# Token-routed experts: weight splitting and four token groups in one unrolled block

**Trace summary.** How to read it: one execution, slowest core, us unless ns; L and a number is a source line. 1 busy time by engine, 2 the same in 40 slices (tenths; PEclk the granted TensorE clock), 3 DMA queues, 4 the chain that set the end, 5 groups by cost and what they waited for, 6 DMA issues and landing times. The chain is left out here.

```text
span 1272.9 us, 26581 instructions
## 1 busy us (share of the span) xinstructions
PE 1132.4 (89%) x9988; PEld 973.3 (76%) x9988; DVE 856.0 (67%) x2447; ACT 638.7 (50%) x1595; POOL 183.6 (14%) x220
## 2 busy tenths in 40 slices
PE   3999999999999974999979999836898898998787
PEld 2898899899889973888868888724777787776666
DVE  4777467557656748666546666569888888877442
ACT  4644444444444424433424243246688877876331
POOL 0422222132222211000000000120022201221100
PEclk9999999999999995999989999667879988888789
DMA  9010000000000002000000000210000000000034
GB/s 301 23 45 1 1 1 2 1 2 1 1 1 1 1 27 65 1 1 1 1 3 1 1 1 1 51 32 28 31 30 31 30 6 27 31 2 3 24 90 136
DMA packets 31150, 32.96 MB, mean 26 GB/s; under 512 B 9404, under 2 KB 26412, under 8 KB 31020
## 3 DMA queue, kind: packets, MB, share of 16 engines
q1 hardware_dynamic: 31020, 31.22, 8.0%
HBM read 29.04 MB, written 2.17 MB: 25 GB/s over the span
## 5 line engine op out<-in xcount | busy, mean ns | idle before, releaser
L1141 PE MATMUL b_ps<-ln_high,b_high 128*128 128x512 f32 x256 | 101.8, 398 | 28.2 <-PEq L60 21.3
L363 DVE TENSOR_TENSOR a_ps<-a_ps,causal 128x256 f32<-128x256 f32 x128 | 54.7, 427 | 100.4 <-PE a_ps L633 100.3
L1044 DVE TENSOR_TENSOR gate_up_raw<-gate_up_raw,b_ps 128x512 f32<-128x512 f32 x64 | 43.3, 686 | 92.8 <-PE b_ps L1141 60.8
L681 PE MATMUL a_ps<-a_wo_high,a_oT 128*128 128x256 f32 x512 | 101.7, 283 | 0.1
L1141 PE MATMUL b_ps<-ln_low,b_high 128*128 128x512 f32 x256 | 101.4, 396 | 0.0
L1141 PE MATMUL b_ps<-ln_high,b_low 128*128 128x512 f32 x256 | 101.4, 396 | 0.0
L1100 ACT ACTIVATE gate_up_raw<-b_ps 128x512 f32<-128x512 f32 x64 | 37.5, 599 | 122.1 <-PE b_ps L1141 122.0
L1168 PE MATMUL b_ps<-b_wd_high,b_mid 128*128 128x256 f32 x512 | 96.4, 283 | 0.0
L506 ACT ACTIVATE a_probs<-a_ps,a_negmax 128x128 f32<-128x128 f32 x128 | 47.1, 368 | 88.7 <-DVE a_negmax L369 79.4
L518 ACT CAST a_oT<-a_ps 128x512 fp32r<-128x512 f32 x64 | 37.6, 588 | 107.6 <-PE a_ps L659 107.6
L346 POOL TENSOR_TENSOR a_probs<-a_probs,a_inv 128x256 f32<-128x256 f32 x64 | 40.3, 629 | 339.6 <-DVE a_inv L383 339.6
(11 more groups left out here) (407 smaller groups left out, 3084.4 us busy)
## 6 DMA issues: line engine op xcount, KB each, us to landing
c_a_all<-a_scratch SPq DMA_DIRECT2D x8, 768.0 KB, 3.7
d_main<-in_D_main SPq DMA_DIRECT2D x14, 256.5 KB
x<-in_hidden SPq DMA_DIRECT2D x4, 512.0 KB, 10.7
a_raw<-in_A_q SPq DMA_DIRECT2D x4, 512.0 KB, 8.2
gate_up_raw<-in_A_o SPq DMA_DIRECT2D x1, 2048.0 KB, 14.1
gate_up_raw<-in_B_g SPq DMA_DIRECT2D x1, 2048.0 KB, 12.2
gate_up_raw<-in_B_u SPq DMA_DIRECT2D x1, 2048.0 KB, 8.4
b_wd<-in_B_d SPq DMA_DIRECT2D x1, 2048.0 KB, 8.5
```

What stands on the lines that cost most here:

```text
L363: nc.vector.tensor_tensor(diagonals, diagonals, r.causal[:].rearrange("p (o k) -> p o k", o=1).to_broadcast([P, 2, P]), ALU.add).then_inc( ...
L681: mm = nc.tensor.matmul(ps[:, out_bank(job), 0:HID], opart, wpart, start=(k == 0 and j == 0), stop=(k == QUARTER - 1 and j == len(passes) ...
L1044: nc.vector.tensor_tensor(product[:, m, :], silu[:, m, :], ps[:, UP[m], :], ALU.mult).then_inc(product_ready, 1)
L1141: mm = nc.tensor.matmul(ps[:, bank, :], wpart, xpart, start=(j == 0), stop=(j == len(passes) - 1))
```

**Old kernel.**

| what | value |
|---|---|
| median of 3 runs | 1267.13 us (1266.49 to 1271.07) |
| the profiled execution's own time | 1274.62 us |
| its span in the trace | 1272.9 us |
| PE (TensorE matmul) busy | 1132.4 us, 89% |
| DVE (VectorE) busy | 856.0 us, 67% |
| ACT (ScalarE) busy | 638.7 us, 50% |
| POOL (GpSimd) busy | 183.6 us, 14% |

**Task.**

```python
def _L0_ffn_ref(x, Wg, Wu, Wd, Ga, Gb, Ua, Ub, Da, Db, Wr, temperature):   # E = 8, F = 256, R = 64, NL = 2
    def _router_weights(x, Wr, temperature):
        logits = jnp.einsum('btd,de->bte', x, Wr)
        inhibition = jax.nn.sigmoid(logits / temperature)
        in_zone = (inhibition >= GOLDEN_LOWER) & (inhibition <= GOLDEN_UPPER)
        distance = jnp.abs(inhibition - GOLDEN_CENTER)
        w = jnp.exp(-distance / 0.1) * in_zone.astype(x.dtype)
        no_expert = w.sum(axis=-1, keepdims=True) < 1e-08
        fb = jnp.exp(-distance / 0.3)
        _, top2 = jax.lax.top_k(fb, 2)
        fb_w = fb * jax.nn.one_hot(top2, E, dtype=x.dtype).sum(axis=-2)
        fb_w = fb_w / jnp.clip(fb_w.sum(axis=-1, keepdims=True), 1e-08)
        w = jnp.where(no_expert, fb_w, w)
        return w / jnp.clip(w.sum(axis=-1, keepdims=True), 1e-08)
    weights = _router_weights(x, Wr, temperature)
    gate = jnp.einsum('btd,edf->ebtf', x, Wg)
    up = jnp.einsum('btd,edf->ebtf', x, Wu)
    gate = gate.at[:NL].add(jnp.einsum('btd,edr,erf->ebtf', x, Ga, Gb))
    up = up.at[:NL].add(jnp.einsum('btd,edr,erf->ebtf', x, Ua, Ub))
    mid = jax.nn.silu(gate) * up
    out = jnp.einsum('ebtf,efd->ebtd', mid, Wd)
    out = out.at[:NL].add(jnp.einsum('ebtf,efr,erd->ebtd', mid[:NL], Da, Db))
    return jnp.einsum('bte,ebtd->btd', weights, out)
...
x = x + _L0_ffn_ref(_layernorm(x, axis=-1), L0_ffn_Wg, ...)
```

**Modification.** The setup and the four rounds become one block without loop or barriers inside. The experts are taken in the order 2 to 7, 0, 1, so that those with low-rank parts come last. Only the splits of two experts' gate and up weights, and the first part of the routing of group 0, stand ahead of the products; for each later expert ScalarE rounds its weights and VectorE (gate, up) or GpSimd (down) subtracts the low half two experts ahead, during the passes of group 0. The low-rank products go between the first passes, the router's weights are loaded during the attention, and the raw down weights of the two low-rank experts are loaded into the place of gate and up weights that were split already. Each group has its own semaphores for norm and routing. Bodies that stay as they were but for the numbering of the passes (mids, add, hidden_product) are cut below, and so are most removed lines, which stand in the listing above.

```diff
@@ -326,6 +326,7 @@
                 sp.wait_ge(wo_split, SPLITS)
                 next_weights.load(sp, 1)
+                next_weights.load_router(sp)
             @block.gpsimd
             def _(pool):
         sp.dma_start(self.raw[:, k], self.sources[k].rearrange("e (c p) f -> p e c f", p=P)
                      ).then_inc(self.loaded[k], 16)
-
-def experts(nc, r, ahead, gate_up_weights, Wd, Ga, Gb, Ua, Ub, Da, Db, Wr, temperature):
+    def load_router(self, sp):
+        sp.dma_start(self.temp[:], self.router[1].rearrange("(a n) -> a n", a=1).to_broadcast([P, 1])
+                     ).then_inc(self.router_loaded, 16)
+        sp.dma_start(self.wr[:], self.router[0].rearrange("(c p) e -> p c e", p=P)).then_inc(self.router_loaded, 16)
...
+        EXPERT_ORDER = list(range(NLORA, NE)) + list(range(NLORA))
+        PLAIN = NE - NLORA
+        wd = sb("wd", [P, PLAIN, FC, HID])
+        wd_lora = raw[:, :, EXPERT_ORDER[2]]
+        silu, product = [raw[:, k, EXPERT_ORDER[0]:EXPERT_ORDER[0] + FC].rearrange("p e c f -> p e (c f)")
+                         for k in range(2)]
+        lora_a = ahead.xnT[1].rearrange("p c t -> p (c t)")[:, 0:3 * FE].rearrange("p (k f) -> p k f", k=3)
+        lora_b = sb("lora_b", [P, 3, FE])
...
+        JOBS_IN_DOWN = 3
+        LORA_JOBS = 3 * NLORA
+        PASSES = GROUPS * NE
+        LAST_GROUP = GROUPS - 1
+        HIGHS = [(0, 0), (1, 0), (0, 1), (1, 1)]
+        for e in range(NE):
+            HIGHS += [(2, e)] + ([(0, e + 2), (1, e + 2)] if e + 2 < NE else [])
+        def wait_low(engine, k, e):
+            if k == 2:
+                engine.wait_ge(low_pool, e + 1)
+            else:
+                engine.wait_ge(low_vector, 2 * e + k + 1)
+        def raw_down(x):
+            return wd_lora[:, x] if x < NLORA else wd[:, x - NLORA]
+        def turn_at(i):
+            return 3 if i == 0 else 1
+        def parts(k, e):
+            x = EXPERT_ORDER[e]
+            if k == 2:
+                return raw_down(x), wd_high[:, x], wd_low[:, x]
+            return raw[:, k, x], high[:, k, x], low[:, k, x]
+        def take_low(engine, eng, k, e):
+            src, rounded, rest_of = parts(k, e)
+            engine.wait_ge(high_done, HIGHS.index((k, e)) + 1)
+            return eng.tensor_tensor(rest_of, src, rounded.bitcast(F32), ALU.subtract)
+        def lora_bank(job):
+            return DOWN[job] if job < JOBS_IN_DOWN else TURN
+        with nc.Block() as block:
             @block.sync
             def _(sp):
...
+                by_row = Wd.rearrange("e (c p) f -> p e c f", p=P)
+                sp.dma_start(wd[:], by_row[:, NLORA:NE]).then_inc(wd_loaded, 16)
                 for k, (a, b) in enumerate(((Ga, Gb), (Ua, Ub), (Da, Db))):
...
+                    sp.dma_start(lora_a[:, k], a.rearrange("l r d -> (l r) d")).then_inc(loaded, 16)
+                    sp.dma_start(lora_b[:, k], b.rearrange("l r f -> (l r) f")).then_inc(loaded, 16)
+                wait_low(sp, 1, 2)
+                for x in range(NLORA):
+                    sp.dma_start(wd_lora[:, x], by_row[:, x]).then_inc(wd_loaded, 16)
+                sp.wait_ge(wd_loaded, 16 * (1 + NLORA))
+                sp.wait_ge(loaded, 16 * 6)
             @block.gpsimd
             def _(pool):
                 nc.gpsimd.iota(rank_of[:], pattern=[[-1, NE]], base=NE, channel_multiplier=0,
                                allow_small_or_imprecise_dtypes=True).then_inc(setup_done, 1)
...
+                for e in range(NE):
+                    take_low(pool, nc.gpsimd, 2, e).then_inc(low_pool, 1)
...
+                def add_low_rank(job):
+                    k, e = job // NLORA, job % NLORA
+                    dve.wait_ge(lora_ready, job + 1)
+                    if k == 2:
+                        dve.wait_ge(wd_loaded, 16 * (1 + NLORA))
+                    dst = (raw_down(e) if k == 2 else raw[:, k, e]).rearrange("p c f -> p (c f)")
+                    nc.vector.tensor_tensor(dst, dst, ps[:, lora_bank(job), :], ALU.add).then_inc(lora_taken, 1)
...
+                take_low(dve, nc.vector, 0, 0).then_inc(low_vector, 1)
+                take_low(dve, nc.vector, 1, 0).then_inc(low_vector, 1)
+                dve.wait_ge(gate_up_weights.router_loaded, 16 * 2)
+                nc.vector.reciprocal(inv_temp[:], temp[:]).then_inc(setup_done, 1)
+                dve.wait_ge(setup_done, 2)
+                routers[0].zones(dve)
+                take_low(dve, nc.vector, 0, 1).then_inc(low_vector, 1)
+                routers[0].distances(dve)
+                take_low(dve, nc.vector, 1, 1).then_inc(low_vector, 1)
+                routers[0].in_zone(dve)
+                routers[0].pick_first(dve)
+                mids(0)
+                for job in range(JOBS_IN_DOWN):
+                    add_low_rank(job)
+                routers[0].pick_second(dve)
+                routers[0].fallback(dve)
+                routers[0].weights(dve)
+                for g in range(PASSES):
+                    i, e = g // NE, g % NE
+                    turn = turn_at(i)
+                    if e == 0:
+                        if i == LAST_GROUP:
+                            dve.wait_ge(added, GROUP_TILES * NE)
+                        ahead.statistics(dve, LN[i], next_tile(i))
+                    if g + 1 < PASSES:
+                        mids(g + 1)
+                    if g + 2 < NE:
+                        take_low(dve, nc.vector, 0, g + 2).then_inc(low_vector, 1)
+                        take_low(dve, nc.vector, 1, g + 2).then_inc(low_vector, 1)
+                    if e == turn + 5 and i < LAST_GROUP:
+                        routers[i + 1].weights(dve)
+                    if i == 0 and JOBS_IN_DOWN + e < LORA_JOBS:
+                        add_low_rank(JOBS_IN_DOWN + e)
+                    if e == turn - 1:
+                        ahead.normalise(dve, LN[i], next_tile(i))
+                    add(g)
+                    if e == turn:
+                        ahead.take_low(dve, LN[i], ps[:, TURN, :], 0, (i + 1) % 2)
+                    if e == turn + 1:
+                        ahead.take_low(dve, LN[i], ps[:, TURN, :], 1, (i + 1) % 2)
+                    if i < LAST_GROUP:
+                        if e == turn + 2:
+                            routers[i + 1].zones(dve)
+                            routers[i + 1].distances(dve)
+                        if e == turn + 3:
+                            routers[i + 1].in_zone(dve)
+                            routers[i + 1].pick_first(dve)
+                        if e == turn + 4:
+                            routers[i + 1].pick_second(dve)
+                            routers[i + 1].fallback(dve)
+                            if e == NE - 1:
+                                routers[i + 1].weights(dve)
+            @block.scalar
+            def _(act):
+                def take_high(k, e):
+                    src, rounded, rest_of = parts(k, e)
+                    if EXPERT_ORDER[e] < NLORA:
+                        act.wait_ge(lora_taken, NLORA * k + EXPERT_ORDER[e] + 1)
+                    nc.scalar.copy(rounded, src).then_inc(high_done, 1)
...
+                for k in range(2):
+                    act.wait_ge(gate_up_weights.loaded[k], 16)
+                    take_high(k, 0)
+                take_high(0, 1)
+                routers[0].sigmoid(act)
+                take_high(1, 1)
+                routers[0].weightings(act)
+                for g in range(PASSES):
+                    i, e = g // NE, g % NE
+                    turn = turn_at(i)
+                    silus(g)
+                    if i == 0:
+                        if e == 0:
+                            act.wait_ge(wd_loaded, 16)
+                        take_high(2, e)
+                    mid_highs(g)
+                    if i == 0 and e + 2 < NE:
+                        take_high(0, e + 2)
+                        take_high(1, e + 2)
+                    if e == turn - 1:
+                        ahead.root(act, LN[i])
+                    if e == turn + 1:
+                        ahead.take_high(act, LN[i], ps[:, TURN, :], 0, (i + 1) % 2)
+                    if e == turn + 2:
+                        ahead.take_high(act, LN[i], ps[:, TURN, :], 1, (i + 1) % 2)
+                    if e == turn + 3 and i < LAST_GROUP:
+                        routers[i + 1].sigmoid(act)
+                        routers[i + 1].weightings(act)
             @block.tensor
             def _(pe):
...
+                def gate_up(g):
+                    for m in range(FC):
+                        if g >= 1:
+                            pe.wait_ge(silu_ready, FC * (g - 1) + m + 1)
+                        if g < NE and m == 0:
+                            wait_low(pe, 0, g)
+                        hidden_product(GATE[m], 0, g, m, gate_ready)
+                        if g >= 1:
+                            pe.wait_ge(product_ready, FC * (g - 1) + m + 1)
+                        if g < NE and m == 0:
```

(143 more changed lines are left out.)

253 lines of the change are left out of this document (26 added, 227 removed).

**After the run.** Change in run time: -2.5%.

The kernel after takes 1241.01 us (median of 4 runs, 1239.83 to 1242.3) against 1266.81 us of the kernel before (4 runs, 1265.86 to 1271.07). The medians are 25.8 us apart, a ratio of 0.9796. The ratio is estimated at 0.9747 with a 95% interval of 0.9698 to 0.9796; taken of 1266.81 us that is a gain of 32 us, between 26 and 38. The kernel is faster, and how much is known to some 6 us only. Its profiled execution took 1240.05 us, with a span of 1238.3 us, against 1272.9 us in the trace of before.

A forecast was written before the change was run, and what follows sets the result against it. The prediction took TensorE to set the pace, except in the setup and the seams between rounds. Gains of 21 us (setup), 10.6 us (seams) and 3 us (clock) sum to 35 us, or 1232 us, range 1221 to 1247.

The forecast's parts named there:

- The setup, the 35.5 us ahead of the first product: Setup ahead of the first group: about 14.5 of 35.5 us remain once splits stand between products, a gain of 21 us.
- about 5.3 us: First group: low-rank products stay on TensorE's path, 10.60 us at the lower clock, about half of that at full clock.
- 4 us of bubbles: First group: TensorE waits 4 us in all, from VectorE's added low halves, additions and routing, and GpSimd's subtractions.
- 1.5 us until the first split is there: Ahead of the first group's products: 1.5 us added to the remaining setup time for the first split.
- The seams: Between rounds: the gaps go, 3.7 us plus 6.9 us at the loop's turn, together 10.6 us.
- about 3 us of clock behind the long one at the loop's turn: Behind the loop's turn: granted clock 0.95 over 66 us; without the gap most of those 3.3 us return, counted as 3.
- the 3.7 us of idle time ahead of two rounds: Gaps between rounds apart from the loop's turn: 21.3 less the setup's 17.6 us, a gain of 3.7 us.
- VectorE as the new bound, the prediction's rival: First group: VectorE bounds it, passes wait for low halves stretched by GpSimd; the whole ends at 1274 us; slower 0.02.
- stalls for the fetching of unrolled instructions, the rival's other half: Unrolled passes: instruction fetching stalls TensorE 1.2 us in each of 32, helping eat the gain, ending at 1274 us; slower 0.02.
- taking the layer's 35 us from the median of three executions: Whole kernel: the summed gain of 35 us was turned into a time of 1232 us.

**Why the prediction was right, and where it missed.**

The prediction was 1232 us with a range of 1221 to 1247 us; the kernel took 1241.01 us against 1266.81 us. The direction and the mechanism held: the main cause of the gain is the overlap of the splits with the products of the first group, and the runs show it. With the splits, low-rank products and routing left in their own block and only the seams between the groups removed, the experts' layer took 314.6 us; with the overlap as well it took 293.9 us, 20.7 us less. Seen from the other side, with the whole change in but all splits and low-rank products put back ahead of the first product, it took 313.7 us, 19.8 us more than with the overlap, and the whole kernel took 1266.58 us (1260.31 to 1270.13), each execution longer than any of the kernel after (1239.83 to 1248.5). Before the change the layer took 329.4 us.

- **The setup, the 35.5 us ahead of the first product, was predicted to give 21 us; it gave 19.8 to 20.7 us.** The first gate product starts 32.9 us earlier (473.49 us instead of 506.35), and part of that goes into the first group, which now holds the low-rank products (about 5.2 us) and one gap of 2.46 us with about 1.5 us of slow matmuls behind it. That is what the prediction had put at about 5.3 us and 4 us of bubbles. Its 1.5 us until the first split is there were not needed: the first gate product follows the router's logits without a gap.
- **The seams were predicted at 10.6 us and about 3 us of clock behind the long one at the loop's turn, 13.6 us together; they gave 14.8 us.** With the loop alone written out, the experts' layer fell from 329.4 to 322.4 us: the idle time at the turn went from 6.9 to 1.7 us, and the 48 matmuls behind it from 12.99 to 10.99 us, so the clock was worth 2 us and not 3. With the barriers gone too the layer fell to 314.6 us, 7.8 us more, of which the prediction had counted only the 3.7 us of idle time ahead of two rounds; the last group's unused logits, 1.7 us on TensorE, also went. The sum came out by terms that were off in both directions, which is luck in part.
- **VectorE as the new bound, the prediction's rival, did not come.** In the first passes it is busy 6.2 to 8.3 of 10 us, and TensorE waited for it once. What lengthened the first passes was the low-rank products, 1.9 us once and about 1.1 us in each of three passes.
- **Nor did stalls for the fetching of unrolled instructions, the rival's other half.** The prediction put them at 1.2 us in each of 32 passes, a price that no run shows. In the layer after the change 21 transfers of instructions arrive (13 of queue q8, 8 of q14), and TensorE's matmuls have no wait there beyond 2.46 us for VectorE, 1.55 us at the start of the layer and 1.0 us for ScalarE.
- **The step that missed is the last one: taking the layer's 35 us from the median of three executions.** The prediction had the experts' layer right (35.5 us measured, 34.6 us predicted). But it read the 35 us in the trace of an execution of 1274.62 us and took them from 1267.13 us. From 1274.62 us the same sum gives 1239.6 us, and the traced execution of the kernel after took 1240.05 us. In later runs on three chips the kernel before took 1272.46 us (25 executions), 1274.49 us (13) and 1274.24 us (9), and only 7 of these 47 took 1266.81 us or less. Against the 1274.49 us the kernel after gained 31.5 us (1243.01 us on the same chip), against its first four executions 25.8 us. So the 9.2 us by which the gain of the whole kernel fell short in the first comparison are to a large part a low starting value; whether chance or that chip made it low is not known.

What makes the executions of the kernel before differ was narrowed down, not settled. The first two layers of each kernel, run without the last two, repeat to under 1 us (802.65 and 773.11 us). The experts' layer took 293.93 and 293.88 us in two traces after the change, and 329.4 to 330.1 us in three before it. What differs between the traces of the whole kernels lies in the two later layers, whose code the change doesn't touch: the same 5524 matmuls took 472.7 to 487.9 us in nine traces, at a granted clock of 0.80 to 0.83 over the stretch, below the 0.93 to 0.98 of the experts' layer. TensorE's busy time there is 391.6 us in the shortest of these stretches and 402.8 us in the longest, so most of the 15 us are slower matmuls. The kernels with the loop alone undone, with the rounds in one block, and with the splits ahead took 485.1, 481.2 and 482.3 us there, against 472.7, 479.7 and 473.6 us in the kernel before, and so their medians moved less than their experts' layer: the loop alone, 7 us in the layer, gave a ratio of 1.0027 (0.999 to 1.0063). The Trainium skill, TensorE: Matmul & The Clock Gate, section "Part 1: The HAM clock gate", says that TensorE's slow state is the default and that recent activity releases it; the experts' layer agrees, since its clock rose from 0.93 to 0.98 as its gaps went.

Why the later layers run slower behind some programs stays open. The idea that it is TensorE's work without a break ahead of them was tried and found no support: with a pause of 36 us put between the layers the kernel took 38.8 us more, so nothing came back (the pause also changed the numbers that the later layers work on). In the kernel after itself they took 473.6 and 475.3 us, no longer than in the kernel before. That the loop's turn is short in the fastest executions of the kernel before would account for 5 to 7 us: with the last two layers left out the turn was short, 2.09 us, and the two kernels were only 29.5 us apart. Three traces of the whole kernel before show it at 6.6 to 6.9 us, but none is of an execution below the median, so it isn't excluded.

**What to carry to other kernels.**

A setup stage in which the bounding engine mostly waits is worth most of its idle time once only the first pieces stand ahead of the work: here about 20 of 35 us, with what the engine must do itself, and a gap of 2.5 us with the low clock behind it, as the rest. Write the sum for the stage, and measure the stage. To turn it into a time of the whole, start from the execution in which the stage was read, or from the median of many executions: here the median of three lay 7.5 us below the traced one, and a layer's gain of 35 us, which the traces repeat to 1 us, showed as 26 us in the medians of four. Leave out the later layers to see whether the scatter is theirs.

**What the runs showed of the hardware.**

- The turn of a loop cost TensorE 6.6 to 6.9 us of idle time in three traces of the whole program and 2.09 us in the same loop of the program with the last two layers left out, no more than a seam without a turn (1.7 to 2.2 us). In the three long turns two transfers of 16 KB on an instruction queue (q8) fall into the idle time; in the short one, and in the 1.7 us of the seam with the loop written out, there is none. So the loading of the loop's instructions is the likely cause; no run changed it alone, and why the shorter program does without it is not known.
- Execution times of the whole program scatter by 15 to 19 us on one chip, those of its first two layers by 1 us.
- A VectorE operation of 32 columns with both inputs in SBUF took 1.14 us while GpSimd subtracted, and 0.19 us otherwise; a product with one input in PSUM kept its 0.69 us beside GpSimd at 503.18 us. The Trainium skill, SBUF — State Buffer, section "SBUF: two separate sides", says that a VectorE operation with two SBUF inputs and a GpSimd operation that reads SBUF lock each other out for a whole instruction; the trace agrees. With eight subtractions spread over eight passes it cost TensorE at most a part of the one gap of 2.46 us.
- With all splits ahead, the low-rank products waited 7.23 us for their weights, which are issued behind the 1.5 MB of down weights; placed behind the first gate and up products they did not wait at all.
